# Layer 3 of a graph-attention block: leaky ReLU by ScalarE's Prelu, and another order of its passes in the queues

### What does this kernel compute?

```python
Wh = jnp.matmul(h, W)
s_i = Wh @ a[:F_out, 0]
s_j = Wh @ a[F_out:, 0]
e = _leaky(s_i[:, :, None] + s_j[:, None, :])      # slope 0.2
e = jnp.where(adj > 0, e, jnp.float32(-9000000000000000.0))
attention = jax.nn.softmax(e, axis=1)
h_prime = jnp.einsum('bij,bjf->bif', attention, Wh)
return _leaky(h_prime)                             # added to x
```

### Which lines change?

The leaky score of a chunk becomes one ScalarE Prelu of the row in PSUM, with the column's score as bias; subtracting the largest score moves into the exponential's bias `shift3`, which VectorE computes at the end of the step before. The row then carries the raw scores, and TensorE spreads it one projection earlier. The leaky output becomes one Prelu from PSUM. `keep` and `empty` are computed a step earlier by another instruction form. Four Prelus and four exponentials stand ahead of most other ScalarE work, and the weight passes ahead of VectorE's work on the mask's diagonal.

```diff
--- before.py
+++ after.py
@@ -187,8 +187,9 @@
         h2T = [sb(f"h2T_{i}", [P, HEADS, NODES], F32R) for i in range(2)]
         whole = [sb(f"whole{i}", [P, NODES]) for i in range(2)]
         rz2 = sb("rz2", [P, NC])
-        low_row = sb("low_row", [P, NODES])
-        low_col = sb("low_col", [P, NC])
+        above3 = sb("above3", [P, NC])
+        largest3 = sb("largest3", [P, NC])
+        shift3 = sb("shift3", [P, NC])
         z3 = sb("z3", [P, NC])
         rz3 = sb("rz3", [P, NC])
         small = sb("small", [P, NC, DIM])
@@ -244,11 +245,10 @@
         y3_made = sem("y3_made")
         ez_made = sem("ez_made")
         elu_made = sem("elu_made")
-        low_row_made = sem("low_row_made")
-        expo_made = sem("expo_made")
+        shift3_made = sem("shift3_made")
+        leaky_made = sem("leaky_made")
         e3_made = sem("e3_made")
         rz3_made = sem("rz3_made")
-        small_made = sem("small_made")
         out_made = sem("out_made")
 
         x_v = x.rearrange("b (c p) d -> b p c d", p=P)
@@ -434,12 +434,12 @@
                 turned_whole(s, f"elu{h}", 0, ACT.Identity, minus_one[:])
                 turned_hi(s, f"elu{h}", 0, h2T, h)
 
-            def low_sums(s, a):
+            def leaky_sums(s, a):
 
                 use, b = SUMS.use(s, "sum3", a)
                 act.wait_ge(sums_full, use + 1)
                 nc.scalar.activation(small[:, 2 * a:2 * a + 2, :], sums_b[b][:].rearrange("p (c f) -> p c f", c=2),
-                                     ACT.Copy, scale=SLOPE).then_inc(small_made, 1)
+                                     ACT.Prelu, alpha=SLOPE).then_inc(sums_free, 1)
 
             def mask_turned(s, j):
 
@@ -452,9 +452,20 @@
                                                 accum_out=count[s.front.slot][:, c:c + 1])
                 last.then_inc(turn_free, 1)
 
+            def leaky3(s, c):
+
+                use, b = ROWS.use(s, "row3")
+                act.wait_ge(rows_full, use + 1)
+                nc.scalar.activation(prob3[:, c, :], rows_b[b][:], ACT.Prelu, bias=xl3[:, c, DIM + 1:DIM + 2],
+                                     alpha=SLOPE).then_inc(leaky_made, 1)
+
             def exps3(s, c):
-                act.wait_ge(expo_made, s.tail.n * NC + (c + 1))
-                nc.scalar.activation(prob3[:, c, :], prob3[:, c, :], ACT.Exp, scale=keep[:, c:c + 1]).then_inc(e3_made, 1)
+
+                act.wait_ge(leaky_made, s.tail.n * NC + (c + 1))
+                if c == 0:
+                    act.wait_ge(shift3_made, s.tail.n + 1)
+                nc.scalar.activation(prob3[:, c, :], prob3[:, c, :], ACT.Exp, scale=keep[:, c:c + 1],
+                                     bias=shift3[:, c:c + 1]).then_inc(e3_made, 1)
 
             def scale3(s, c):
                 act.wait_ge(rz3_made, s.tail.n * NC + (c + 1))
@@ -485,24 +496,26 @@
                     proj1(s, 0)
                     proj1(s, 1)
                 if s.tail:
-                    use, b = ROWS.use(s, "row3")
-                    act.wait_ge(rows_full, use + 1)
-                    nc.scalar.activation(low_row[:], rows_b[b][:], ACT.Copy, scale=SLOPE).then_inc(low_row_made, 1)
+                    leaky3(s, 0)
                 if s.front:
                     proj1(s, 2)
                 if s.tail:
+                    leaky3(s, 1)
+                if s.front:
+                    proj1(s, 3)
+                if s.tail:
+                    leaky3(s, 2)
+                    leaky3(s, 3)
                     exps3(s, 0)
-                if s.front:
-                    proj1(s, 3)
-                if s.tail:
                     exps3(s, 1)
+                if s.back:
+                    from_proj(s, "proj2", 0, xl2[:, 0, :])
+                if s.tail:
                     exps3(s, 2)
-                if s.back:
-                    from_proj(s, "proj2", 0, xl2[:, 0, :])
+                    exps3(s, 3)
                 if s.front:
                     score_exps(s.front, 0, sc1, y1[:, :, :, HEAD_DIM])
                 if s.tail:
-                    exps3(s, 3)
                     scale3(s, 0)
                 if s.back:
                     from_proj(s, "proj2", 1, xl2[:, 1, :])
@@ -520,11 +533,11 @@
                     mask_turned(s, 0)
                     mask_turned(s, 1)
                 if s.tail:
-                    low_sums(s, 0)
+                    leaky_sums(s, 0)
                 if s.back:
                     score_exps(s.back, 1, sc2, xl2[:, :, DIM:DIM + 1])
                 if s.tail:
-                    low_sums(s, 1)
+                    leaky_sums(s, 1)
                 if s.back:
                     act.wait_ge(r_made[1], s.back.n + 1)
                     for c in range(NC):
@@ -672,10 +685,11 @@
             def scores3(s):
 
                 top(s, "3", sc3)
-                nc.vector.tensor_scalar(sc3.rel[:], xl3[:, :, DIM:DIM + 1], sc3.top[:], None, ALU.subtract
-                                        ).then_inc(reach_made[2], 1)
-                settle(nc.vector.tensor_scalar(low_col[:], xl3[:, :, DIM + 1], sc3.top[:], 0.0, ALU.add, ALU.max))
-                settle(nc.vector.tensor_scalar(low_col[:], low_col[:], -FALL, None, ALU.mult))
+                settle(nc.vector.tensor_scalar(above3[:], xl3[:, :, DIM + 1], sc3.top[:], None, ALU.add))
+                settle(nc.vector.scalar_tensor_tensor(out=largest3[:], in0=above3[:], scalar=SLOPE, in1=above3[:],
+                                                      op0=ALU.mult, op1=ALU.max))
+                nc.vector.scalar_tensor_tensor(out=shift3[:], in0=largest3[:], scalar=-1.0, in1=keep[:],
+                                               op0=ALU.mult, op1=ALU.mult).then_inc(shift3_made, 1)
 
             def weights(s, b, name, i, which, sc, into, chunks=range(NC)):
 
@@ -736,35 +750,29 @@
                 dve.wait_ge(prob_full[2], n)
                 nc.vector.reciprocal(rz3[:, c:c + 1], z3[:, c:c + 1]).then_inc(rz3_made, 1)
 
-            def leaky_sums(s, a):
-                use, k = SUMS.use(s, "sum3", a)
-                dve.wait_ge(small_made, s.tail.n * 2 + (a + 1))
-                nc.vector.tensor_tensor(small[:, 2 * a:2 * a + 2, :], small[:, 2 * a:2 * a + 2, :],
-                                        sums_b[k][:].rearrange("p (c f) -> p c f", c=2), ALU.max
-                                        ).then_inc(sums_free, 1)
+            def neighbours(s):
+
+                n = count[s.back.slot]
+                settle(nc.vector.scalar_tensor_tensor(out=keep[:], in0=n[:], scalar=1.0, in1=n[:],
+                                                      op0=ALU.min, op1=ALU.min))
+                settle(nc.vector.scalar_tensor_tensor(out=empty[:], in0=keep[:], scalar=-1.0, in1=minus_ones[:],
+                                                      op0=ALU.mult, op1=ALU.subtract))
 
             def step(s):
                 if s.t == 0:
                     prepare_w2_w3()
-                if s.tail:
-                    settle(nc.vector.tensor_scalar(keep[:], count[s.tail.slot][:], 1.0, None, ALU.min))
-                    settle(nc.vector.tensor_scalar(empty[:], keep[:], -1.0, 1.0, ALU.mult, ALU.add))
-                    use, k = ROWS.use(s, "row3")
-                    dve.wait_ge(low_row_made, s.tail.n + 1)
-                    for c in range(NC):
-                        nc.vector.scalar_tensor_tensor(out=prob3[:, c, :], in0=low_row[:], scalar=low_col[:, c:c + 1],
-                                                       in1=rows_b[k][:], op0=ALU.add, op1=ALU.max
-                                                       ).then_inc(expo_made, 1)
+                if s.front:
+                    peak(s, "1", 0, xl1[:, :, WIDE:WIDE + HEADS], sc1)
+                if s.tail:
+                    dve.wait_ge(leaky_made, (s.tail.n + 1) * NC)
                     nc.vector.engine_nop().then_inc(rows_free, 1)
                     weights3(s, 0)
                 if s.front:
-                    peak(s, "1", 0, xl1[:, :, WIDE:WIDE + HEADS], sc1)
+                    scores1(s)
                 if s.tail:
                     weights3(s, 1)
-                if s.tail:
                     weights3(s, 2)
-                if s.front:
-                    scores1(s)
+                    weights3(s, 3)
                 if s.front:
 
                     use, _ = TURN.use(s, "mask", 1)
@@ -773,8 +781,6 @@
                         own = mask[s.front.slot][:, c, c * P:(c + 1) * P]
                         last = nc.vector.tensor_tensor(own, own, ident_b[:], ALU.max)
                     settle(last)
-                if s.tail:
-                    weights3(s, 3)
                 if s.after:
                     k = s.after.slot
                     dve.wait_ge(x_loaded[k], s.after.half * 16 + 16)
@@ -790,8 +796,7 @@
                 if s.back:
                     scores2(s)
                 if s.tail:
-                    leaky_sums(s, 0)
-                    leaky_sums(s, 1)
```

(18 more changed lines are left out.)

### Where does the old version spend its time?

How to read it: one execution, slowest core, us unless ns; L and a number is a source line. 1 busy time by engine, 2 the same in 40 slices (tenths; PEclk the granted TensorE clock), 3 DMA queues, 4 the chain that set the end, 5 groups by cost and what they waited for, 6 DMA issues and landing times.

```text
span 903.0 us, 16867 instructions
## 1 busy us (share of the span) xinstructions
PE 844.2 (93%) x6240; PEld 790.9 (88%) x6240; DVE 703.7 (78%) x1831; ACT 507.8 (56%) x1141; POOL 372.6 (41%) x380
## 2 busy tenths in 40 slices
PE   3689999999999999999999999999999999999864
PEld 3588999999999999999999999999999999999753
DVE  6756879787887978787897978788797878879623
ACT  4344664747565574756556574756657475653523
POOL 5433444343454434345444444444443434543211
PEclk9799999999999999999999999999999999999968
DMA  7010101111110111111101111111011110000000
GB/s 260 26 48 24 28 22 48 48 48 48 47 48 19 30 48 48 47 49 48 28 23 46 48 48 48 48 47 32 18 48 48 48 48 24 1 23 3 1 23 23
DMA packets 27647, 37.37 MB, mean 41 GB/s; under 512 B 944, under 2 KB 18736, under 8 KB 27568
## 3 DMA queue, kind: packets, MB, share of 16 engines
q1 hardware_dynamic: 27568, 36.31, 12.8%
HBM read 27.92 MB, written 8.39 MB: 40 GB/s over the span
## 4 chain that ended last, share of the span: by engine, by line
PE 77%; DVE 17%; ACT 2%; issue 2%; DMA 1%; POOL 1%; SPq 0%; POOLq 0%; DVEq 0%
PE sums L933 42%; PE proj L899 26%; DVE prob L688 6%; PE rows L916 4%; DVE hn L836 3%; DVE z L704 2%; PE turn L952 2%; PE rows L908 2%; PE turn L885 2%; PE turn L989 2%; DVE elu L715 1%; ACT xl L398 1%; DMA o<-in_L_gnn_att_dst 1%; DVE rz L702 1%; DVE prob L615 0%
## 5 line engine op out<-in xcount | busy, mean ns | idle before, releaser
L933 PE MATMUL sums<-y,prob 128*128 128x129 f32 x2048 | 260.7, 280 | 6.3 <-DVE prob L688 5.3
L933 PEld LDWEIGHTS sums<-y,prob 128*128 128x128 f32 x2048 | 244.6, 194 | 15.8 <-DVE prob L688 7.6
L933 PE MATMUL sums<-xl,prob 128*128 128x256 f32 (+1 forms) x1024 | 234.9, 383 | 6.7 <-DVE prob L733 5.0
L688 DVE SCALAR_TENSOR_TENSOR prob<-rows,r,mask 128x512 f32<-128x512 f32 x320 | 223.7, 742 | 1.2 <-PE rows L916 1.0
L933 PEld LDWEIGHTS sums<-xl,prob 128*128 128x128 f32 x1024 | 190.7, 191 | 35.0 <-issue 5.6
L899 PE MATMUL proj<-w,hT 128*128 128x264 f32 (+2 forms) x1152 | 157.8, 293 | 6.4 <-POOL hT L340 6.2
L899 PEld LDWEIGHTS proj<-w,hT 128*128 128x128 f32 x1152 | 147.4, 194 | 9.0 <-POOL hT L340 6.9
L340 POOL TENSOR_TENSOR hT<-whole,hT 128x512 fp32r<-128x512 f32 x64 | 80.2, 1274 | 173.5 <-ACT hT L413 173.5
L398 ACT COPY xl<-proj 128x258 f32<-128x258 f32 (+2 forms) x256 | 95.1, 372 | 61.4 <-PE proj L899 59.4
L349 POOL TENSOR_TENSOR y<-xl,y 128x512 f32<-128x512 f32 x64 | 71.4, 1145 | 139.5 <-ACT y L420 139.5
L340 POOL TENSOR_TENSOR h2T<-whole,h2T 128x512 fp32r<-128x512 f32 x64 | 82.2, 1285 | 81.2 <-ACT h2T L413 81.1
(11 more groups left out here) (80 smaller groups left out, 1018.7 us busy)
## 6 DMA issues: line engine op xcount, KB each, us to landing
adj_in<-in_adj SPq DMA_DIRECT2D x16, 1024.0 KB, 5.1
x_in<-in_x SPq DMA_DIRECT2D x16, 512.0 KB, 3.8
out_x<-o SPq DMA_DIRECT2D x16, 512.0 KB, 2.8
prob<-in_L_gnn_W SPq DMA_DIRECT2D x2, 512.0 KB, 7.1
o<-in_L_gnn_att_src SPq DMA_DIRECT2D x1, 256.0 KB, 4.7
o<-in_L_gnn_att_dst SPq DMA_DIRECT2D x1, 256.0 KB, 6.6
prob<-in_L_gnn_W SPq DMA_DIRECT2D x1, 256.0 KB, 8.9
small<-in_L_gnn_a SPq DMA_DIRECT2D x2, 128.0 KB, 7.6
```

The source lines that it names most:

```text
L688: nc.vector.scalar_tensor_tensor(out=into[:, c, :], in0=rows_b[k][:], scalar=sc.r[:, c, i:i + 1], in1=mask[b.slot][:, c, :], op0=ALU.max, ...
L933: last = nc.tensor.matmul(sums_b[k][:, j * n:(j + 1) * n], weight[:, c, d * P:(d + 1) * P], y(c), start=(c == 0), stop=(c == NC - 1))
```

### How long did it take before?

| | before |
|---|---|
| time, median of 3 runs | 906.75 us (905.2 to 906.87) |
| profiled execution, its own time | 905.13 us |
| its span | 903.0 us |
| TensorE (PE) busy | 844.2 us, 93% |
| VectorE (DVE) busy | 703.7 us, 78% |
| ScalarE (ACT) busy | 507.8 us, 56% |
| GpSimd (POOL) busy | 372.6 us, 41% |
| L755, leaky scores on VectorE, x64 | 43.6 us, 743 ns of one |
| L742, leaky output on VectorE, x32 | 22.0 us, 687 ns of one |
| L733, weight pass of layer 3 on VectorE, x64 | 50.7 us, 792 ns of one |
| L407, a ScalarE pass 128x512 from PSUM, x64 | 38.0 us, 594 ns of one |

### What was expected?

The prediction took TensorE to set the time mid-run, working 51.45 of 51.8 us per graph. It summed -3.35 us from the last two steps and +1.4 from late peaks to about -2: 904.8 us, range 902.0 to 908.5.

### Did it help?

New time over old: 1.0555, so slower.

The changed kernel takes 954.86 us (median of 4 runs, 952.05 to 962.31) against 905.98 us before: the ratio is 1.0555, 95% interval 1.0508 to 1.0601. It is 5.6% slower, where the prediction said 0.2% faster and put the slowest case at 909 us.

What follows compares the result with a forecast made beforehand.

Steps and rivals of the forecast that it cites:

- That VectorE's saved time becomes idle time: Middle of the run: layer 3's maxima leaving VectorE (four of 0.68 us, two of 0.69 per graph) only add idle time.
- That the peak is late by 0 to 0.3 us: Layer 2's peak at about 490.9 instead of 489.81, TensorE wanting it at 490.86: a wait of 0 to 0.3 us.
- That a stall costs its own length: TensorE's wait for layer 2's peak counted only as its duration: say 0.1 us in 14 graphs, 0.4 if slower.
- That the last two steps give back 3.35 us: Last two steps, TensorE starved and scores on the chain: -0.8 and -0.6, then -1.2 and -0.75, together -3.35 us.
- forecast 0.8 shorter: Next to last step: four Prelus and two exponentials replace the maximum and three exponentials, without `keep`'s 1.24 us: about -0.8.
- 1.95 less was forecast: Last step: -1.2 us from low_row and four maxima becoming Prelus, -0.75 from the output maximum going.
- not 1.2: Last step: low_row and four maxima (2.66 us) become four Prelus on ScalarE, -1.2 us.
- That it ends slower through the peak, at 909 us: Slower case, chance 0.24: late layer-2 peak stalls TensorE 0.4 us in each of 14 graphs, +5.6 - 3.4, 909.0 us.
- 1.4 behind was forecast: Before the last two steps: layer 2's late peak makes TensorE wait, say 0.1 us in 14 graphs, +1.4 us.

### Why was the prediction wrong?

**The main cause.** VectorE's passes with two operands in SBUF ran beside GpSimd's products y1 of layer 1, and each slowed the other. With four Prelus ahead of the first exponential, the third and the fourth weight pass of layer 3 and the four passes on the mask's diagonal moved into GpSimd's 5 us of work. The weight passes took 1.61 and 1.34 us instead of 0.75, the diagonal 2.14 instead of 0.62. In the traces each slowed pass ends a fixed time after the GpSimd product beside which it began: a weight pass 0.55 us after it, in all 28 slowed ones of the changed kernel and all 14 of the kernel before, a diagonal pass 0.08 us after it, in 28. The peak of layer 2's scores, a pass of 0.16 us that TensorE needs and that stands next but one in VectorE's queue, came 3.0 us later than without the overlap, and TensorE stood 2.39 us for it in 13 steps. With a single wait added, by which GpSimd starts y1 after the diagonal, and the order of every queue kept, the changed kernel took 902.89 us instead of 954.86, against 904.84 of the kernel before.

The Trainium skill, "SBUF — State Buffer", section "Who interferes with whom", says that a VectorE instruction with two SBUF inputs contends with a GpSimd instruction that reads SBUF, and one with at most one SBUF input, outside the two-port modes, does not. The traces agree on both: 0.75 against 1.61 us for the weight pass, and 1.41 us for two passes with their rows in PSUM, with y1 beside them or not.

**The account of the 50.0 us between the two spans.** Waits for the peak: 32.0 (13 of 2.39, one of 0.95). The slower clock at them in eight steps: 12.6. The first product of layer 3, 2.26 us instead of 1.89, in about 14 steps: 5. The end of the run, from layer 2's peak in step 15 on, gives back about 1.4; the remaining 2 or so is spread in pieces of about 0.15 us a step that were not traced further.

**That VectorE's saved time becomes idle time: right.** In the kernel with the overlap removed VectorE is busy for 37.84 us of a full step instead of 42.99, and the step still takes 51.85 us, as it did before (51.8 to 51.9).

**That the peak is late by 0 to 0.3 us: the step that failed.** The prediction took every pass ahead of the peak at its length in the kernel before, and had the peak 1.1 us later than there. The order and the start were right: the first weight pass began 0.1 us from where it was forecast. The lengths were wrong, because they came from a kernel in which most of these passes ran while GpSimd was idle. The sum missed 1.5 us for two weight passes and 1.5 for the diagonal. The signs were there: of the 64 weight passes in the kernel before, one in each of 14 steps took 0.97 us instead of 0.75, the one beside y1, and another pass on two SBUF operands, that of layer 1's ELU (128x512), ran from 0.68 to 1.33 us. With the overlap removed the peak was written 0.15 us before TensorE wanted it, where the kernel before had 0.9, and the wait was 0.

**That a stall costs its own length: too low.** Standing 2.39 us for the peak came in eight steps with a granted clock of 0.50, or 1.2 GHz, for over 3 us, which made a stretch of 5.34 us last 6.7 to 7.0. With a peak made late in the kernel before, by more statistics and nothing else, waits of 2.34 to 2.37 us came with it in 2 of 13 steps, and the time was 943.87 us. Which steps it strikes is open: five waits of 2.39 us had no such sequel.

**That the last two steps give back 3.35 us: too large, and what came was mostly luck.** Measured from one transpose of layer 3's peak to the next, the next to last step went from 43.51 to 41.71 us, 1.8 less where 1.4 was forecast, but not for the reasons given. The missing output maximum gave its 0.6. The stretch up to layer 2's peak, forecast 0.8 shorter, became 1.0 longer, at a granted clock of 0.85 instead of 1.00. And 2.2 us came from products behind it that met a faster clock: 32 of them took 7.84 us at 1.00 instead of 9.24 at 0.82, and 24 took 4.72 at 0.62 instead of 5.53 at 0.50. The last step went from 21.39 to 21.65 us, 0.3 longer where 1.95 less was forecast. There the four maxima left the chain, but ScalarE's four Prelus stand ahead of its exponentials, so that the first exponential began 3.09 us after the transpose instead of 3.14, and the first product of layer 3 gained 0.1 us, not 1.2. The 16 products up to the first output then took 6.32 us at a clock of 0.58 instead of 5.35 at 0.69, and the missing output maximum gave 0.6.

**That it ends slower through the peak, at 909 us:** the place was right and the size was not, 0.4 us a step assumed and 2.39 measured, and the clock was not in it.

With the overlap gone the changed kernel takes 1.95 us less than the kernel before (ratio 0.998, 0.997 to 0.999), as good as the number that was forecast, but by another sum: it is 1.55 us ahead at the end of step 15, where 1.4 behind was forecast, and the last two steps give 1.15, not 3.35. That agreement is luck. How much of the 1.95 us the change brings and how much the added wait is open, as the kernel before with the same wait was not run.

### What carries over to other kernels?

When a change moves work in a queue, look up not only how long the moved instructions were but what GpSimd did beside them, and what it will do at the new time. The mean of a group mixes both cases, while its smallest and largest durations show them apart. Then look for the short instruction behind the moved ones that TensorE waits for. A pass on two SBUF operands that begins beside a product of GpSimd is to be counted to the end of that product and some 0.55 us more for 128x512, as here. Here either cure brought nearly all of the loss back: 902.89 us by keeping GpSimd's work away, 907.71 us by taking the peak out from behind the long passes.

### What did the runs show that was not expected?

A wait can pay: starting GpSimd's y1 2.5 us later (5.27 us after the first weight pass instead of 2.75) made it shorter itself, 4.07 instead of 4.97 us for four products, and the kernel 52 us faster. The slowing follows the GpSimd instruction and not the size of the pass: the same weight pass took 0.97, 1.34 or 1.61 us, according to where in a product it began, and a diagonal pass on 128x128 bf16 went from 0.218 us to as much as 1.08, five times, while a statistics pass on one operand stayed at 0.41. And the clock does not follow the length of a single wait: waits of 2.38 or 2.39 us came with full clock in five steps and with half clock in eight.
